# Attention phase: the rotation products move from VectorE to GpSimd over ScalarE copies, and the order of the work changes on TensorE, ScalarE, VectorE and GpSimd

### Which function is being tuned?

```python
q = _apply_rope(q, cos, sin)          # x * cos + rot * sin
k = _apply_rope(k, cos, sin)
scores = jnp.einsum('bhqd,bhkd->bhqk', q, k) * scale
attn = jax.nn.softmax(jnp.where(causal, scores, -jnp.inf), axis=-1)
out = jnp.einsum('bhqk,bhkd->bhqd', attn, v)
qp = jnp.einsum('bhtd,hd->bht', q[..., :3], head_dirs)
kp = jnp.einsum('bhtd,hd->bht', k[..., :3], head_dirs)
geo = qp[..., :, None] * kp[..., None, :]
geo_attn = jax.nn.softmax(jnp.where(causal, geo, -jnp.inf), axis=-1)
geo_out = jnp.einsum('bhqk,bhkd->bhqd', geo_attn, v)
out = out + head_scales[None, :, None, None] * (geo_out - out)
out = out.transpose(0, 2, 1, 3).reshape(b, t, c) @ Wo.T
```

### What does the change do?

The two products with the table leave VectorE. ScalarE copies the four projections from PSUM into a new SBUF tile `made` (two copies of 128 x 512), and GpSimd multiplies them by the table. TensorE's geo products move behind the first weighing, and the scores of group 0 of the next sequence move ahead of the second weighing. ScalarE takes the score exponentials of group 0 ahead of the geo ones. VectorE reads the maxima of the next sequence's group 0 before it makes the geo columns. GpSimd spreads the values before it rotates.

```diff
+        made = s.sb("made", [128, 2, 2 * T])
...
             def front_geo(b, par):
-                pe.wait_ge(k.tq, b + 1)
+                pe.wait_ge(k.q_copied, b + 1)
                 pe.wait_ge(k.q_ready, b + 1)
...
-                pe.wait_ge(k.tk, b + 1)
+                pe.wait_ge(k.k_copied, b + 1)
                 pe.wait_ge(k.k_ready, b + 1)
...
             front_geo(0, 0)
+            scores(0, 0, 0)
             for b in range(B):
                 par = b % 2
-                scores(b, par, 0)
                 if b + 1 < B:
                     front_qk(b + 1)
                 scores(b, par, 1)
+                weigh(b, 0)
                 if b + 1 < B:
                     front_geo(b + 1, 1 - par)
-                weigh(b, 0)
                 if b > 0:
                     mix(b - 1)
+                if b + 1 < B:
+                    scores(b + 1, 1 - par, 0)
                 weigh(b, 1)
                 if b + 1 < B:
                     front_v(b + 1)
...
+            def copy_qk(b):
+                act.wait_ge(k.q_made, b + 1)
+                act.wait_ge(k.tq, b)
+                nc.scalar.activation(made[:, 0, :], q_rows_ps[:, :], ACT.Copy).then_inc(k.q_copied, 1)
+                act.wait_ge(k.k_made, b + 1)
+                act.wait_ge(k.tk, b)
+                nc.scalar.activation(made[:, 1, :], k_wide_ps[:, :], ACT.Copy).then_inc(k.k_copied, 1)
+
+            copy_qk(0)
             front(0, 0)
             for b in range(B):
                 par = b % 2
+                att_exps(b, 0)
+                if b + 1 < B:
+                    copy_qk(b + 1)
                 geo_exps(b, par, 0)
-                att_exps(b, 0)
                 own_exps(b, par, 0)
                 geo_exps(b, par, 1)
...
-            def front_qk(b):
-                dve.wait_ge(k.q_ready, b)
-                dve.wait_ge(k.q_made, b + 1)
-                nc.vector.tensor_tensor(tq[:, :, :].rearrange("p s t -> p (s t)"), q_rows_ps[:, :], g.t("rope"), ALU.mult)\
-                    .then_inc(k.tq, 1)
-                dve.wait_ge(k.k_ready, b)
-                dve.wait_ge(k.k_made, b + 1)
-                nc.vector.tensor_tensor(tk[:, :, :].rearrange("p s t -> p (s t)"), k_wide_ps[:, :], g.t("rope"), ALU.mult)\
-                    .then_inc(k.tk, 1)
...
-            front_qk(0)
             front_extremes(0)
             front_cols(0, 0)
+            read_max(0, 0)
             for b in range(B):
                 par = b % 2
-                read_max(b, 0)
                 if b > 0:
                     coefs(b - 1)
                 front_v(b)
-                if b + 1 < B:
-                    front_qk(b + 1)
                 turn_att(b, 0)
                 turn_geo(b, 0)
                 read_max(b, 1)
...
                 if b + 1 < B:
                     front_extremes(b + 1)
+                    read_max(b + 1, 0)
                     front_cols(b + 1, 1 - par)
...
+            def turn_pairs(b):
+                for n, (out, copied, turned_by) in enumerate(((tq, k.q_copied, k.tq), (tk, k.k_copied, k.tk))):
+                    pool.wait_ge((k.q_ready, k.k_ready)[n], b)
+                    pool.wait_ge(copied, b + 1)
+                    nc.gpsimd.tensor_tensor(out[:, :, :].rearrange("p s t -> p (s t)"), made[:, n, :], g.t("rope"), ALU.mult)\
+                        .then_inc(turned_by, 1)
...
+            turn_pairs(0)
             add_turned(0, 0)
...
                 if b > 0:
                     combine(b - 1)
+                spread_values(b)
                 if b + 1 < B:
+                    turn_pairs(b + 1)
                     add_turned(b + 1, 1 - par)
-                spread_values(b)
                 if b + 1 < B:
                     spread_queries(b + 1, 1 - par)
                     geo(b + 1, 1 - par)
```

More of the change, by code:

```diff
@@ L503, in attention_phase @@
         k = s.sems("w_in cleared ones share_ready q_made k_made v_made rows_made kp_made tq tk q_ready k_ready v_turned"
-                   " rows_copied less_qp kp_copied ran_max ran_min ga_made gb_made less_max geo_cols geo_own"
+                   " q_copied k_copied rows_copied less_qp kp_copied ran_max ran_min ga_made gb_made less_max geo_cols geo_own"
                    " recip coef combined out_turned summed out_made x_done")
```

### What does the profiler show before the change?

One profiled execution on the slowest core, in us unless ns is written; L12 is line 12 of the kernel. 1 busy time (PEld: TensorE's weight loads), 2 busy tenths in 40 slices (PEclk: granted clock), 3 DMA queues, 4 the chain that ended last, 5 costly groups with the idle time before them and its releaser, 6 DMA issues. The chain is left out here.

```text
span 2259.0 us, 44786 instructions
## 1 busy us (share of the span) xinstructions
PE 1817.1 (80%) x13802; PEld 1493.3 (66%) x13802; DVE 1625.2 (72%) x5179; ACT 1336.2 (59%) x3237; POOL 1192.5 (53%) x1241
## 2 busy tenths in 40 slices
PE   5688888888886664784998599999978951999995
PEld 4567777777774343332665388888867841999993
DVE  7588888888886696344998688888856751555554
ACT  4466666666663599223877388888736631565551
POOL 3266666666662000582322488888862775444440
PEclk8689999999997665796999799999986655999996
DMA  3000000000002211334210000000022111222217
GB/s 119 13 1 2 1 2 2 2 2 1 2 2 97 80 36 36 64 44 108 85 38 10 0 1 1 1 1 1 1 101 84 49 53 55 70 64 66 66 50 228
DMA packets 103545, 92.62 MB, mean 41 GB/s; under 512 B 11728, under 2 KB 93904, under 8 KB 102608
## 3 DMA queue, kind: packets, MB, share of 16 engines
q1 hardware_dynamic: 80272, 63.26, 9.0%
q0 software_dynamic: 14592, 22.30, 3.8%
q10 hardware_dynamic: 8448, 4.20, 0.6%
HBM read 46.74 MB, written 42.98 MB: 40 GB/s over the span
## 5 line engine op out<-in xcount | busy, mean ns | idle before, releaser
L624 ACT ACTIVATE attn_p_geo<-attn_kp_wide,attn_geo_cols 128x32 f32<-128x32 f32 (+6 forms) x448 | 179.7, 494 | 173.5 <-DVE attn_geo_cols L711 173.5
L583 PE MATMUL attn_out<-attn_turned,attn_v_diag 64*64 64x256 f32 (+7 forms) x4096 | 175.8, 331 | 76.2 <-DVE attn_turned L731 72.6
L583 PEld LDWEIGHTS attn_out<-attn_turned,attn_v_diag 64*64 64x64 f32 x4096 | 157.3, 157 | 112.5 <-issue 101.8
L2845 POOL DMA_INDIRECT choice_rows<-ffn_y,ffn_xg x136 | 130.3, 958 | 172.4 <-DVE ffn_y L2952 168.9
L2225 POOL TENSOR_TENSOR delta_A<-delta_A,delta_sW 128x256 f32<-128x256 f32 x256 | 187.0, 730 | 58.1 <-ACT delta_sW L2089 20.2
L569 PE MATMUL attn_score<-attn_k,attn_q_diag 128*128 128x64 f32 (+5 forms) x1024 | 183.5, 323 | 0.0
L2089 ACT ACTIVATE delta_sW<-delta_W,tables_sb 128x256 f32<-128x256 f32 x256 | 128.9, 506 | 78.7 <-DVE delta_W L2184 76.0
L638 ACT ACTIVATE attn_p_att<-attn_score,attn_mx 128x224 f32<-128x224 f32 (+7 forms) x512 | 145.7, 387 | 45.3 <-DVE attn_mx L719 45.3
L2015 PE MATMUL delta_u<-delta_m,tables_sb 128*128 128x256 f32 x512 | 161.0, 396 | 4.0 <-DVE delta_m L2162 4.0
L2023 PEld LDWEIGHTS delta_out<-delta_m,tables_sb 128*128 128x128 f32 x1024 | 132.9, 195 | 44.1 <-POOL delta_m L2236 40.4
L569 PEld LDWEIGHTS attn_score<-attn_k,attn_q_diag 128*128 128x128 f32 x1024 | 155.2, 199 | 10.2 <-issue 4.1
(11 more groups left out here) (398 smaller groups left out, 5073.0 us busy)
## 6 DMA issues: line engine op xcount, KB each, us to landing
ffn_xg<-rows SPq DMA_DIRECT2D x136, 66.0 KB, 1.9
acc<-route_zero SPq DMA_DIRECT2D x10, 832.0 KB
comb_rows<-choice_rows SPq DMA_DIRECT2D x32, 256.0 KB
rows<-route_rows SPq DMA_DIRECT2D x8, 640.0 KB, 3.5
load_rows<-in_x SPq DMA_DIRECT2D x16, 256.0 KB, 3.6
bT<-acc SPq DMA_DIRECT2D x16, 256.0 KB, 3.9
qT<-acc SPq DMA_DIRECT2D x16, 256.0 KB, 4.7
x_kept<-xT SPq DMA_DIRECT2D x16, 256.0 KB, 2.1
```

Source lines behind the costliest of these rows:

```text
L583: last = nc.tensor.matmul(O[pair][HALF * kind:HALF * kind + HALF, gr * T + SLOT * n:gr * T + T], v_diag[rows, gr, n], turned[rows, kind, g ...
L624: nc.scalar.activation(p_geo[:, gr, EARLY_OFF[n]:EARLY_OFF[n + 1]], kp_wide[:, par, gr, 0:n, :].rearrange("p n i -> p (n i)"), ACT.Exp, sc ...
L2845: nc.gpsimd.indirect_dma_start(g.choice_rows, bass.IndirectOffsetOnAxis(xg[:, n % RING, D:D + 1].bitcast(U32), 0), y[:, n % RING, :], None ...
```

### How long did it take before?

| what | value |
|---|---|
| median of 3 runs | 2260.26 us |
| the profiled execution's own time, and its span | 2260.83 us, 2259.0 us |
| granted TensorE clock, mean of the span | 0.86 |
| busy: PE, VectorE, ScalarE, GpSimd | 1817.1, 1625.2, 1336.2, 1192.5 us |
| one sequence of the attention phase (five sequences in 93.6 us) | about 18.7 us |

### What was predicted before the run?

The prediction took GpSimd's ring of 16.1 us, and another about as long, to set the pace; 0.8 us of waiting made 16.9 us a pass. Saving 31 times 1.8 us, about 56 us, gave 2205 us, range 2188 to 2234 us.

### Faster or slower?

New time over old: 1.0244, so slower.

The changed kernel takes 2317.48 us (median of 9 runs, 2305.47 to 2324.98) against 2260.64 us before (10 runs): 1.0244 times the time before, with a 95% interval from 1.0225 to 1.0263. It is about 57 us slower. The profiled execution has a span of 2316.3 us.

A forecast was written before the change was run, and what follows sets the result against it.

The forecast's parts named there:

- VectorE would fall from 16.6 to 15.2 us a pass: VectorE's busy time per pass: losing two products of about 0.65 us takes it from 16.6 to 15.2 us.
- ScalarE 13.1 us and GpSimd 14.6 us: Busy times per pass after ScalarE gains two copies of about 0.67 us and GpSimd two products of 1.08 us.
- The new order fills TensorE's wait of 2.5 us: TensorE's 2.5 us wait for the last transposes before the second weighing would be filled with the next scores.
- GpSimd's ring of 16.1 us: GpSimd's 14.6 us of work plus its 1.5 us wait for the columns each pass, claimed to need 16.1 us.
- a ring through rotation, geo products, scores, second weighing and GpSimd's mixing: Hand-overs across engines, also through the output transposes, claimed to be about as long as GpSimd's 16.1 us.
- the forecast pass of 16.9 us: Predicted length of each of 31 passes, from 16.1 us plus 0.8 us of waiting; 18.7 us before.
- Rings that meet cost 0.8 us more: Estimated extra waiting per pass where rings of this length meet on four engines: 0.8 us, giving 16.9 us.
- The slow case: Copies waiting for projections delay geo exponentials, GpSimd's work delays scores: 18.9 us a pass, 2266 us; slower by over 0.2%: 0.05.
- the forecast gain: Saving over the whole kernel: 31 passes times 1.8 us, about 56 us.

### Why was the prediction wrong?

**The main cause of the loss is TensorE's low clock in a wait that the new order put into a ring.** ScalarE's copies of the next projections stand ahead of the geo exponentials, so these wait for the end of TensorE's pass. The geo transposes on VectorE then come late, TensorE stands idle for 2.97 us ahead of the first weighing, and its granted clock falls to 0.50. The weighing takes 4.17 us instead of 2.22 us, the geo products behind it are slowed by about 0.8 us too, and all of this is on the ring that sets the pass. With idle matmuls put into that wait, and nothing else changed, the clock stayed at 1.00 and the kernel took 2232.8 us instead of 2317.5 us: 85 us, more than the 57 us that the change lost. A pass fell from 20.48 us to 17.75 us, under the 18.72 us of the kernel before.

**What makes the wait so long is the place of the copies.** With the copies moved behind the geo exponentials of group 0 the wait fell to 1.55 us, the clock stayed at 1.00, and the kernel took 2221.3 us, 1.8% less than before the change. So either remedy, the filled wait or the copies moved, turns the loss into a gain. The place of the copies by itself, with the clock at 1.00 in both, is the difference between 2232.8 and 2221.3 us.

Point by point:

- *VectorE would fall from 16.6 to 15.2 us a pass.* Right in kind: 15.5 us.
- *ScalarE 13.1 us and GpSimd 14.6 us.* Right: 13.1 and 14.8 us. A GpSimd product took 1.27 us instead of 1.08 us.
- *The new order fills TensorE's wait of 2.5 us.* Wrong. The wait ahead of the second weighing went, and a wait of 2.97 us ahead of the first weighing came.
- *The pace would be set by GpSimd's ring of 16.1 us and by a ring through rotation, geo products, scores, second weighing and GpSimd's mixing.* This is the step that failed, in two parts. The ring that sets the pass is another one: from the first weighing along TensorE's order to the projections, through ScalarE's copies and geo exponentials to VectorE's transposes, and back. GpSimd's rotated keys were ready 2.8 us before TensorE came to use them. And the sum had no term for TensorE's clock. Of the 3.6 us between the forecast pass of 16.9 us and the measured 20.48 us, the clock is 2.7 us, since the ring took 17.75 us with the wait filled; the ring itself is the other 0.85 us.
- *Rings that meet cost 0.8 us more, 16.9 us a pass.* The estimate took TensorE's work as fixed. In the profile before, the second weighing already took 3.62 us at a clock of 0.60 behind a wait of 2.45 us, and 2.9 us in every other pass. The change moved that kind of wait to another place, and there it cost 2.7 us a pass, where filling the wait of the kernel before gave back only 14.5 us in all, about 0.4 us a pass.
- *The slow case: copies that wait for the projections hold up the geo exponentials, 18.9 us a pass, 2266 us.* The first half of this mechanism is what happened. It was given too small a size, because the clock was left out of it, and too small a chance; its second half, GpSimd's longer work holding up the scores, did not happen.

Was the forecast gain there at all? The new order brings most of it: with the products left on VectorE and all the rest of the new order kept, a pass took 17.10 us and the kernel 2216.8 us, about 44 of the 56 us that were forecast. Even the change as it stands gains once the clock is kept up on both sides: with TensorE's wait filled the changed kernel stands at 0.9872 [0.9855, 0.9888] of the kernel before, and the kernel before, filled in the same way, at 0.9938 [0.9915, 0.9961]. The move of the products to GpSimd adds nothing to it that these runs can tell: with the copies in a better place the ratio to the kernel before was 0.9819 [0.9803, 0.9835], with the products on VectorE 0.981 [0.9787, 0.9833]. Part of what VectorE gave up comes back in another form: in the run with the copies moved it is busy 16.5 us a pass (82.38 / 5), not 15.2 us, because some of its operations then meet GpSimd's and take longer; the two shown in the last section add 1.2 us a pass over the changed kernel. Left open is how much of the pass in that run is due to these meetings; it was not tried.

### What carries over to other kernels?

When work is put on another engine, look at what stands behind it in that engine's order: a copy that waits for the end of another engine's pass delays everything after it, however short it is itself. Follow the ring through each engine's order once around, and not only the busy sums, before the pace is named. A wait of a few microseconds on TensorE is not only its own length: price the matmuls behind it at the lower clock, from rows of the same kernel, and see first whether they lie on the path.

### What did the runs show of the hardware?

The granted clock fell behind some short waits and not behind others, and the length of the wait alone did not decide it. Behind 2.97 us (the changed kernel) the next weighing ran at 0.50 in 4.17 us, pass after pass. Behind about 2.4 us (the kernel before) it took 3.6 and 2.9 us in turn, at 0.60 in the longer case. Behind 2.2 to 2.3 us (the products on VectorE) it ran at 1.00 in 25 passes and took 2.9 or 3.8 us in four. Behind 1.55 us (the copies moved) it ran at 1.00. The fall did not always come within the wait: with the geo products first, the clock was 1.00 over the 3.75 us of idleness and fell only in the geo products behind it. The runs differ in the work around the wait too, so no limit is read from them. Idle matmuls that fill the wait kept the clock at 1.00 in both kernels where they were tried.

Two VectorE operations with both inputs in SBUF took longer where a GpSimd operation was already running. In the run with the copies moved, the small product L759 took 0.74 us, and 0.19 us in the changed kernel; the scan L703 took 1.33 us, and 0.68 us there. In the timeline L759 ends at 451.22, just behind GpSimd's L867 (451.17), and the scan ends 0.55 us behind the two operations of GpSimd's L805 (462.25). The reciprocal L756, with one input, ran wholly beside L867 in 0.35 us; in the kernel before, with GpSimd idle, it took 0.34 us:

```profile
450.09 0.35 DVE L756 RECIPROCAL attn_coef<-attn_oT 128x32 f32<-128x32 f32 x1
450.48 0.74 DVE L759 TENSOR_TENSOR attn_coef<-attn_coef,attn_share 128x32 f32<-128x32 f32 x1
...
461.47 1.33 DVE L703 TENSOR_TENSOR_SCAN attn_run_max<-attn_geo_rows 128x256 f32<-128x256 f32 x1
```

```profile
450.09 1.08 POOL L867 TENSOR_TENSOR attn_geo_own<-attn_geo_own,attn_geo_cols 128x512 f32<-128x512 f32 x1
...
458.44 3.81 POOL L805 TENSOR_TENSOR attn_q_diag<-attn_q,tables_sb 128x1024 f32<-128x1024 f32 x2
```

The Trainium skill, "GPSIMD Engine Reference" (1. Specifications), says that GpSimd shares its SBUF interfaces with VectorE, with contention where VectorE's instruction has two SBUF inputs; this trace agrees, with 0.74 against 0.19 us.
